# A gated recurrent layer with a mixture of experts: one more block ahead of the experts, and expert results returned in another row order

### What is the reference?

```python
def _L0_attn_ref(x, ...):
    h = _rmsnorm(x, ln1_w)
    x_in = h @ w_in.T
    gate = jax.nn.sigmoid(h @ w_gate.T)
    a = jax.nn.sigmoid(a_param + x_in @ w_a.T)
    y = gate * _hawk_scan(x_in, a)      # new = a*state + sqrt(1 - a*a + 1e-8)*x, along time
    x = x + y @ w_out.T
    h2 = _rmsnorm(x, ln2_w)
    mlp = jax.nn.silu(h2 @ w_mlp_gate.T) * (h2 @ w_mlp_up.T) @ w_mlp_down.T
    return x + mlp

def _L0_ffn_ref(x, ...):
    logits = x @ gate_w
    top_v, top_i = jax.lax.top_k(logits, 2)
    top_p = jax.nn.softmax(top_v, axis=-1)
    combine = jnp.zeros((T, E), x.dtype).at[jnp.arange(T)[:, None], top_i].add(top_p)
    g = jnp.einsum('th,ehi->tei', x, Wg)
    u = jnp.einsum('th,ehi->tei', x, Wu)
    d = jnp.einsum('tei,eih->teh', jax.nn.silu(g) * u, Wd)
    expert_out = jnp.einsum('te,teh->th', combine, d)
    shared = jax.nn.silu(x @ Sg) * (x @ Su) @ Sd
    return (expert_out + shared).reshape(b, s, h)

xn = _layernorm(x)
s = _L0_attn_ref(xn, ...)
g = _silu(_L0_ffn_ref(xn, ...))
return x + s * g
```

### What was edited?

Seven blocks run ahead of the experts and one behind. `home` numbers the rows of `moved` by partition (row = 32 x partition + token tile), so that what a partition reads for one block is one piece of 2 KB, where it was four of 512 bytes; the reads of two neighbouring blocks are one DMA with pieces of 4 KB. `add_results` takes a range of blocks, and the reads are issued in another order, block 7's first. TensorE's wait for the last tile's output moves from ahead of block 6 to the up product of block 7. On ScalarE and VectorE the final SiLUs, gates and additions move to other places, and block 7's own SiLU has a semaphore of its own.

```diff
--- before.py
+++ after.py
@@ -66,7 +66,7 @@
     SLOTS = TILES * P
     LOOPED = (TILES - 2) // 8 * 8
     QT = NT // 4
-    FRONT = 6
+    FRONT = 7
     EARLY = 4
     RING = 8
     BLANKS = 7
...
@@ -449,7 +450,7 @@
             pool.wait_ge(blank_step, 2)
             pool.iota(blank[:, :, P].bitcast(I32), pattern=[[P, BLANKS]], base=2 * TOK,
                       channel_multiplier=1).then_inc(blank_ready, 1)
-            pool.iota(home, pattern=[[P, NT]], base=0, channel_multiplier=1).then_inc(home_moved, 1)
+            pool.iota(home, pattern=[[1, NT]], base=0, channel_multiplier=NT).then_inc(home_moved, 1)
 
             pool.memset(ident[:, :], 0.0).then_inc(const_step, 1)
             pool.memset(ones[:, :], 1.0).then_inc(const_step, 1)
@@ -507,39 +508,38 @@
                     y_tile[:, t % 4, :], None
                 ).then_inc(tile_back[t % RING], 16)
 
-            def add_results(f, c):
+            def moved_rows(c, f0, f1):
+                return moved[c * TOK : (c + 1) * TOK, :].rearrange("(p t) d -> p t d", t=NT)[:, f0 * BT : f1 * BT, :]
+
+            def add_results(f0, f1, c):
                 if c == 0:
-                    pool.wait_ge(shared_done, f + 1)
+                    pool.wait_ge(shared_done, f1)
                 else:
-                    pool.wait_ge(added[f], 16)
-                pool.dma_start(
-                    shared[:, f * BT : (f + 1) * BT, :],
-                    moved[c * TOK + f * BLK : c * TOK + (f + 1) * BLK, :].rearrange("(t p) d -> p t d", p=P),
-                    accum_op=ALU.add,
-                ).then_inc(added[f], 16)
-
-            for k in range(RING):
-                pool.wait_ge(tile_back[k], 16 * -(-(TILES - k) // RING))
-            for f in range(FRONT):
-                add_results(f, 0)
-            for f in range(FRONT):
-                add_results(f, 1)
-            pool.dma_start(
-                last_results[:, :, :], moved[(NB - 1) * BLK : NB * BLK, :].rearrange("(t p) d -> p t d", p=P)
-            ).then_inc(last_loaded, 16)
-            for c in range(2):
-                add_results(NB - 2, c)
-            pool.wait_ge(last_loaded, 16)
-            pool.dma_start(
-                last_results[:, :, :], moved[TOK + (NB - 1) * BLK : TOK + NB * BLK, :].rearrange("(t p) d -> p t d", p=P),
-                accum_op=ALU.add,
-            ).then_inc(last_loaded, 16)
-
-            pool.wait_ge(prefilled, 16)
-            for f in range(EARLY):
+                    pool.wait_ge(added[f0], 16)
+                pool.dma_start(shared[:, f0 * BT : f1 * BT, :], moved_rows(c, f0, f1),
+                               accum_op=ALU.add).then_inc(added[f0], 16)
+
+            def store_sum(f):
                 pool.wait_ge(product_done, f + 1)
                 pool.dma_start(ot[:, f * BT : (f + 1) * BT, :], shared[:, f * BT : (f + 1) * BT, :],
                                accum_op=ALU.add).then_inc(out_added, 16)
+
+            for k in range(RING):
+                pool.wait_ge(tile_back[k], 16 * -(-(TILES - k) // RING))
+            pool.dma_start(last_results[:, :, :], moved_rows(0, NB - 1, NB)).then_inc(last_loaded, 16)
+            add_results(0, 2, 0)
+            add_results(2, 4, 0)
+            pool.wait_ge(last_loaded, 16)
+            pool.dma_start(last_results[:, :, :], moved_rows(1, NB - 1, NB), accum_op=ALU.add).then_inc(last_loaded, 16)
+            add_results(0, 2, 1)
+            add_results(4, 6, 0)
+            add_results(2, 4, 1)
+            add_results(6, 7, 0)
+            add_results(4, 6, 1)
+            add_results(6, 7, 1)
+            pool.wait_ge(prefilled, 16)
+            for f in range(EARLY):
+                store_sum(f)
             pool.wait_ge(out_added, 16 * EARLY)
 
         @block.tensor
@@ -652,6 +652,8 @@
 
             def mlp_up(b, ahead):
                 pe.wait_ge(h2_lo_done, b + 1)
+                if not ahead:
+                    pe.wait_ge(e_out_done, TILES + 3)
                 for j in range(IC):
                     if j == 0:
 
@@ -772,8 +774,9 @@
             turn_h(1)
             pe.wait_ge(wT_taken, 1)
             run_block(0, before=0)
-            with pe.Fori(1, FRONT) as b:
+            with pe.Fori(1, FRONT - 1) as b:
                 run_block(b)
+            run_block(FRONT - 1, ahead=1)
 
 
             def e_turn(i, j):
@@ -817,7 +820,7 @@
                                      wd_flat[:, bass.ds(e * (EC * P) + c * P, P)], start=(c == 0), stop=(c == EC - 1))
                 last.then_inc(e_down_done, 1)
 
-            pe.wait_ge(hT_lo_done, FRONT + 2)
+            pe.wait_ge(h2_lo_done, FRONT)
             pe.wait_ge(experts_known, 1)
             pe.wait_ge(up_lo_done, E)
             pe.wait_ge(down_loaded, 16 * EC)
@@ -844,9 +847,7 @@
             project(FRONT)
             e_down(0, TILES - 1)
 
-            pe.wait_ge(e_out_done, TILES + 3)
-            run_block(NB - 2, ahead=1, projected=1)
-            run_block(NB - 1, ahead=0)
+            run_block(NB - 1, ahead=0, projected=1)
             last_down(NB - 1)
 
         @block.scalar
@@ -974,7 +975,7 @@
                 act.activation(dst, src, ACT.Silu).then_inc(silu_done, 1)
 
             def silu_final(f):
-                act.wait_ge(added[f], 32)
+                act.wait_ge(added[f // 2 * 2], 32)
                 rows = shared[:, f * BT : (f + 1) * BT, :]
                 act.activation(rows, rows, ACT.Silu).then_inc(silu_f_done, 1)
 
@@ -1007,8 +1008,6 @@
                     rec_root(b + 1)
                 if not first:
                     silu_table()
-                    if not ahead:
-                        silu_final(2)
                     take_h2_hi(b)
                     if ahead:
                         rec_gate(q)
@@ -1017,20 +1016,16 @@
                     if first and n == 0:
                         take_h2_hi(b)
                         rec_gate(q)
-                if not ahead:
-                    silu_final(3)
                 for n in range(SC, SC + IC):
                     if split and n >= SC + 2:
                         up_weight_hi(b + 1, n - (SC + 2))
-                    if ahead == 1 and n == SC + IC - 1:
+                    take_silu(b, n, q + 3 * min(ahead, 1) + n)
+                    if not ahead and n == SC + 2:
                         silu_final(0)
-                    take_silu(b, n, q + 3 * min(ahead, 1) + n)
+                        silu_final(1)
                     if n == SC + 1:
                         if ahead:
                             take_shared(b)
-                        else:
-                            for f in range(4, NB - 1):
-                                silu_final(f)
                         if ahead > 1:
                             h_hi(b + 2)
 
...
@@ -1104,15 +1100,17 @@
                     e_hi(0, t + 2)
                 if t + 1 < TILES:
                     e_silu(0, t + 1)
+                else:
+                    block_x_hi(NB - 1)
                 e_copy(0, t)
 
-
-            run_block(NB - 2, ahead=1)
-            block_x_hi(NB - 1)
-            silu_final(1)
             run_block(NB - 1, ahead=0)
+            silu_final(2)
+            silu_final(3)
             act.wait_ge(last_step, 1)
-            act.activation(shared[:, NT - BT :, :], shared[:, NT - BT :, :], ACT.Silu).then_inc(silu_f_done, 1)
+            act.activation(shared[:, NT - BT :, :], shared[:, NT - BT :, :], ACT.Silu).then_inc(last_silu_done, 1)
+            for f in range(4, NB - 1):
+                silu_final(f)
 
         @block.vector
         def _(dve):
...
@@ -1454,28 +1447,26 @@
 
             def last_block(b):
 
-                x_lo(b)
                 middle(b)
-                gate(0)
-                gate(1)
                 make_h2(b)
-                gate(2)
                 make_h2_lo(b)
                 shared_act(b, 0)
                 make_s(b - 1)
                 shared_act(b, 1)
-                gate(3)
                 mlp_product(b, 0)
                 mlp_product(b, 1)
                 last_shared()
-                gate(4)
-                add_x(4)
                 mlp_product(b, 2)
-                gate(5)
+                gate(0)
+                gate(1)
                 mlp_product(b, 3)
-                add_x(5)
-                gate(6)
-                add_x(6)
+                gate(2)
+                gate(3)
+                last_gate()
+                for f in range(4, NB - 1):
+                    gate(f)
+                for f in range(EARLY, NB - 1):
+                    add_x(f)
 
             dve.memset(carry[:, :], 0.0).then_inc(carry_done, 1)
             dve.engine_nop().then_inc(s_done, 1)
...
@@ -1620,6 +1612,7 @@
                 if t + 1 < TILES:
                     e_act(0, t + 1)
                 e_out(0, t - 1)
+            x_lo(NB - 1)
             e_out(0, TILES - 1)
 
             def last_shared():
@@ -1628,18 +1621,20 @@
```

(34 more changed lines are left out.)

### What does the profiler show before the change?

The page is one execution under the profiler, slowest core; times in us unless marked ns, Lnnn a source line. Parts: engine busy times, 40 slices in busy tenths (PEclk is TensorE's granted clock), DMA queues, the critical chain, the costliest instruction groups (busy, mean ns, idle before and its releaser), DMA issues.

```text
span 379.0 us, 7600 instructions
## 1 busy us (share of the span) xinstructions
PE 346.2 (91%) x2246; PEld 316.7 (84%) x2247; DVE 251.0 (66%) x603; ACT 225.8 (60%) x493; POOL 191.5 (51%) x181
## 2 busy tenths in 40 slices
PE   1899567999999999996999999999999999999895
PEld 1788545878888888884999999999999999887774
DVE  4955969979798988785445454545455555378557
ACT  2797374685968676762455555555555555475860
POOL 6000003878888878882244444444444444479380
PEclk9859689999999999998899999999999999999997
DMA  8999900131416410113022221222221221149998
GB/s 208 305 248 188 172 12 3 31 117 44 118 35 191 183 49 28 50 42 70 20 59 71 61 67 56 70 56 70 57 69 56 70 60 58 37 56 170 171 114 165
DMA packets 49683, 35.14 MB, mean 93 GB/s; under 512 B 5520, under 2 KB 46784, under 8 KB 49648
## 3 DMA queue, kind: packets, MB, share of 16 engines
q1 hardware_dynamic: 34416, 20.22, 24.0%
q0 software_dynamic: 14432, 14.17, 18.0%
q10 hardware_dynamic: 816, 0.52, 0.5%
HBM read 19.16 MB, written 16.78 MB: 95 GB/s over the span
## 4 chain that ended last, share of the span: by engine, by line
PE 45%; POOL 28%; DVE 9%; issue 8%; DMA 8%; ACT 2%; SPq 0%; POOLq 0%; DVEq 0%
POOL slots L482 23%; PE pair L816 12%; PE pair L799 6%; PE pair L807 6%; PE pair L801 6%; PE pair L800 6%; POOL results L515 4%; PE turned L781 3%; DMA results<-moved 2%; PE pair L593 2%; DMA wd_sb<-moved 2%; DMA room<-in_L_attn_x_dram 2%; PE pair L587 1%; DMA slots<-xn,slot_i 1%; DMA moved<-state,room 1%
## 5 line engine op out<-in xcount | busy, mean ns | idle before, releaser
L482 POOL DMA_INDIRECT slots<-xn,slot_i x64 | 89.0, 1391 | 75.6 <-DVE slot_i L1378 56.4
L505 POOL DMA_INDIRECT moved<-state,room x71 | 68.2, 960 | 91.6 <-DVE state L1598 91.6
L1590 DVE TENSOR_TENSOR act_e<-rec_room,pair 128x352 f32<-128x352 f32 x71 | 37.0, 521 | 46.7 <-ACT rec_room L1078 46.7
L816 PE MATMUL pair<-wd_sb,rec_room 128*128 x426 | 59.0, 275 | 0.7 <-ACT rec_room L1082 0.7
L1082 ACT ACTIVATE rec_room<-pair 128x384 f32<-128x384 f32 x71 | 34.9, 491 | 37.8 <-PE pair L807 37.8
L816 PEld LDWEIGHTS pair<-wd_sb,rec_room 128*128 128x128 f32 x426 | 56.4, 191 | 0.9 <-issue 0.9
L799 PE MATMUL pair<-up_hi,part_hi 128*128 x142 | 53.0, 373 | 0.0
L1078 ACT ACTIVATE rec_room<-pair 128x352 f32<-128x352 f32 x71 | 32.9, 464 | 33.6 <-PE pair L801 32.8
L801 PE MATMUL pair<-up_hi,part_lo 128*128 x142 | 46.6, 328 | 0.0
L800 PE MATMUL pair<-up_lo,part_hi 128*128 x142 | 46.3, 326 | 0.0
L974 ACT ACTIVATE act_room<-pair 128x512 f32<-128x512 f32 (+1 forms) x48 | 28.6, 597 | 22.9 <-PE pair L551 21.4
(11 more groups left out here) (182 smaller groups left out, 746.1 us busy)
## 6 DMA issues: line engine op xcount, KB each, us to landing
room<-slots SPq DMA_DIRECT2D x71, 65.0 KB
slots<-results SPq DMA_DIRECT2D x10, 455.0 KB, 11.0
results<-moved POOLq DMA_DIRECT2D x14, 256.0 KB, 8.5
room<-in_L_attn_x_dram SPq DMA_DIRECT2D x8, 256.0 KB, 4.8
results<-in_L_ffn_Wg_dram SPq DMA_DIRECT2D x8, 176.0 KB, 3.2
results<-in_L_ffn_Wu_dram SPq DMA_DIRECT2D x8, 176.0 KB, 3.4
moved<-state,room POOLq DMA_INDIRECT x71
wd_sb<-in_L_ffn_Wd_dram SPq DMA_DIRECT2D x2, 512.0 KB, 6.5
```

Source lines behind the costliest of these rows:

```text
L482: pool.indirect_dma_start(slots, bass.IndirectOffsetOnAxis(ap=slot_i[:, c, t : t + 1], axis=0), xn[:, t, 0:ROW], None).then_inc(scattered[ ...
L505: pool.indirect_dma_start(moved, bass.IndirectOffsetOnAxis(ap=x_tile[:, t % RING, P : P + 1].bitcast(I32), axis=0), y_tile[:, t % 4, :], N ...
L816: last = pe.matmul(pair[2][:, 1, 0:P], actT[:, j % 2, c * P : (c + 1) * P], wd_flat[:, bass.ds(e * (EC * P) + c * P, P)], start=(c == 0), ...
L1590: dve.tensor_tensor(act_e[:, j % 2, 0:I], silu_e[:, j % 2, :], pair[j % 2][:, 1, 0:I], ALU.mult).then_inc(e_act_done, 1)
```

### How fast was the old version?

| | |
|---|---|
| Time, median of 3 runs (lowest, highest) | 377.99 us (377.1, 380.1) |
| Profiled execution: its own time, its span | 380.77 us, 379.0 us |
| Busy: TensorE, VectorE, ScalarE, GpSimd | 346.2, 251.0, 225.8, 191.5 us |
| Last of the 64 indirect writes to `slots` lands | 174.80 us |
| First tile turned on TensorE; first up product (L799) | 176.72 us; 177.99 us |
| Granted TensorE clock, 153 to 173.6, 176 to 184, 184 to 200 us | 1.00, 0.57, 1.00 |
| Last write to `moved` lands | 334.47 us |
| First and second half of block 7's results (L527, L533): issued | 350.65 us, 360.97 us |
| The second half lands | 368.04 us |
| SiLU of a block's rows (L979); gate (L1411); add x (L1419) | 0.61 to 0.63; 0.68; 0.69 us |
| Last four operations on VectorE (L1647, L1649) | 375.12 to 376.78 us |
| Accumulating DMAs into the output, issue to landing, median | 6.8 us |
| Highest rate in the first 12 of the page's 40 slices (plain loads) | 305 GB/s |

### Did it help?

Run time went up by 3.2%.

| | before | after |
|---|---|---|
| Time, median of 4 runs (lowest, highest) | 378.24 us (377.1, 380.1) | 390.25 us (389.17, 391.39) |
| Ratio to before, 95% interval | | 1.0319 (1.0277 to 1.036) |
| Span of the profiled execution | 379.0 us | 389.2 us |
| From block 5's projection to the first read of `moved` | 153.05 to 335.26: 182.2 us | 151.37 to 349.04: 197.7 us |
| From that read to the end | 43.7 us | 40.2 us |

The change makes the kernel 12.0 us slower. The last two rows of the table show where: the stage ahead of the reads grew by 15.5 us, the stage behind shrank by 3.5, and 15.5 - 3.5 is 12.0. (The profiles differ by only 10.2, as block 5 began 1.7 us earlier in the second one.)

What follows compares the result with a forecast made beforehand. Reads of moved results, not TensorE, were to set the end: begun at 351.3, 15.5 us at 270 GB/s, ended at 369 plus 1 to land, then final operations and a store; span 377.5, measured 376.5 us, range 369 to 384.

Steps and rivals of the forecast that it cites:

- The seam: Between blocks and experts: block 6 adds about 20 us, gives back 3.05; experts start 17 us later, end 16 later.
- TensorE behind the experts: After the experts, block 7 alone remains: 15 us from projected rows to last up product, ending at 363, kernel about 370.
- TensorE no longer sets the end: Behind the experts, the reads of moved results, beginning at 351.3, set the end instead of TensorE's path to about 370.
- The rate of the reads: Reads of moved results: 4.19 MB in 2 and 4 KB packets at 270 GB/s, 15.5 us, against 165 to 185 today.
- The rival that the prediction named: Accumulating packets cost by bytes, not count: reads stay near 180 GB/s, end at 383 us; slower overall had chance 0.25.
- The tail behind the last read: After the last read: SiLU 0.65, gate 0.7, additions 1.9, last four VectorE operations 1.6, a store 2.4 us.
- The position of reads on the profile: First read of moved results: 335.26 before plus 16 us, so 351.3.

### Why was the prediction wrong?

The forecast was 376.5 us, 0.5% faster, from 369 to 384; measured were 390.25, 3.2% slower.

**The main cause.** The moved block cost 15.5 us ahead of the experts and gave back 3.5 behind them, because behind the experts the end is not TensorE's. It is that of GpSimd's DMAs, none of which can start before the last expert tile is written: 4.19 MB of reads, all but the first accumulating, took 27.6 us, VectorE's last operations ended 4.8 us later, and output sums, stores and the closing drain took another 7.8, together 40.2 us. Before, 43.7 us of DMA and of two blocks' TensorE work lay side by side: the last up product ended at 368.0 and the last read landed at 368.04. Taking one block away uncovers the DMA and shortens little. Two things taken away show it. With plain in place of accumulating reads and without the four output sums, the stage from the first read to the end fell by 13.9 us with seven ahead (40.7 to 26.8, both with the old row order) and by only 3.2 with six (43.7 to 40.5); against the kernel before, seven went from 1.0341 to 1.0022 of its time and six from 1 to 0.9965. Moving the block then gave back 13.7 us behind the experts, near what it costs ahead of them: seven and six stood 0.6% apart, and the move still gained nothing.

**The seam: right.** The forecast was that the experts would start 17 us later and the first read go out 16 us later. Counted from block 5's projection they were 17.6 later (first up product 24.9 us behind it before, 42.5 after) and 15.5 later. Block 6 held TensorE for 20.1 us (171.87 to 191.99), about 20 expected. TensorE's 3.05 us wait for the first expert tile is gone (1.50 us of another wait, for VectorE, stand in its place), and so is the clock at 0.57 that had followed it: the granted clock from 173 to 200 us was 1.00.

**TensorE behind the experts: right, and beside the point.** Block 7's up products were expected 15 us after its projected rows; they took 14.8 (345.73 to 360.5). The end that the forecast gave this path, about 370, has no sum behind it: before, 11.0 us followed the up products (368.0 to 379.0), which would make it 374. The step from there to "TensorE no longer sets the end" holds with that too.

**The rate of the reads: wrong, and the largest term.** The sum took 270 GB/s for pieces of 2 and 4 KB, by the thought that an accumulating read costs by its packets, and had the reads landed 18.7 us after the first issue (351.3 to 370). They took 27.6, at 152 GB/s, so this term was 8.9 us too small. The 305 GB/s at the upper end of the estimate was that of plain loads, and accumulation is what costs: the same 4096-byte packets, of the same reads in the same order, took a median of 328 ns accumulating and 159 ns plain (means 372 and 194), and the stage of the reads 27.6 and 17.6 us. The size of the packets counts as well: accumulating ones of 512 and 2048 bytes took 65 and 178 ns, which fits some 27 ns for each packet and 73 ns for each 1000 bytes (an estimate from these three medians). With six ahead and only the row order changed, 2 KB packets ran at 202 GB/s against 165 with 512 bytes.

The Trainium skill, page "Collectives: The Full Stack", section "The bandwidth ceiling: the fold count and why AG ≠ RS ≠ AR", says of the addition in a ReduceScatter that it is slow because it needs "two source reads", not for its arithmetic, and that it runs at about half the rate of a plain copy. 328 against 159 ns agrees with the half; that a second read is the reason here is shown by no run.

In the new order of reads even 202 GB/s was not held: GpSimd waits with a block's second half until its first has landed, idle for 6.25 us once (362.03 to 368.28), and in the three slices from 369.1 to 371.2 us the rate was 98 to 127 GB/s. What this order costs was not isolated; at 202 GB/s the 4.19 MB would have taken 20.8 us, so an estimate is 7 of the 27.6. The rival that the prediction named was a rate near 180 GB/s, with packets costing by their bytes alone. Its low rate is what came, its reason only in part; its 383 us (384 by the steps of the sum) were still 6 to 7 us short.

**The tail behind the last read: wrong, and left out.** The sum had 7.3 us there: SiLU, gate, additions, last operations, one free store. It was 12.6 (376.6 to 389.2). The engines' part was right, 4.8 us to VectorE's end as in the sum; the outputs behind it took 7.8 where a store of 2.4 was expected. The four output sums, 1.05 MB more in GpSimd's queue, were not in the sum; before, they had landed at 373.9, ahead of the last stores. Now they queue behind every read and land at 383.4, and five stores that were issued over 6.6 us (370.17 to 376.81) are issued over 3.9 (378.64 to 382.52) beside them and land by 386.2. Leaving the sums out gave 4.4 us (390.25 to 385.81). GpSimd's drain then ends 2.3 us behind the stores, 0.7 us before the span does.

**The position of reads on the profile: a small offset.** The first read stood at 349.04 us where 351.3 was forecast, mostly because block 5 began 1.7 us earlier in this profile than in the one before. In the ten profiles block 5's projection begins between 151.2 and 156.6 us, and the granted clock from 20 to 30 us is anywhere from 0.50 to 1.00; the two do not go together throughout (1.00 with 152.8 us, 0.78 with 151.4), so the cause is open. Stages are therefore compared from one event to the next, not by their place in the span.

### What carries over to other kernels?

Before moving work out of a stage, add up for each queue what must happen in that stage whatever is moved, outputs included, by the rate that the same kind of DMA shows in the trace. If that sum lasts as long as the other engine's work beside it, as here, where the reads took 32.8 us (335.26 to 368.04) and TensorE's last up product ended with them, the work beside it is nearly free, and moving it to where it is not free costs most of its length (here 15.5 us ahead of the experts for 3.5 behind them). An accumulating DMA is not priced by a plain load's rate. When the aim is to shorten such a stage, take bytes or accumulation out of the queue first, then move the work that no longer hides.

### What did the hardware show unexpectedly?

The length of GpSimd's drain at the end of the program went with the order of the result rows. With rows in partition order (pieces of 2 and 4 KB) it took 4.89 us with six blocks ahead, 5.05 with seven and 7.67 with seven and plain reads, counted from the landing of its last DMA; with rows in token order (512-byte pieces) 1.70 with six, 1.74 with seven and, with plain reads, 2.28 with six and with seven. Without the output sums it ended 5.3 us behind the last read's landing in partition order and 1.0 in token order. The first pair, 1.70 and 4.89, differs by the row order alone, and there the drain ended the kernel 2.4 us behind the last store. What the drain waits for is not shown by any run here.

Accumulating reads of 512-byte pieces went out in packets of 512 bytes (7680 for the 15 accumulating ones of 16 reads, with seven ahead); made plain, all 16 went out in 1024 packets of 4096 bytes, of a median of 211 ns. So making a read plain changed its packets too, and the price of the accumulation alone is read from packets of equal size and equal pieces.
